# A graph network's rectified messages kept in PSUM instead of SBUF

### Which function is being tuned?

```python
for l in range(3):
    m_in = concatenate([x[dst], x[src], edge_attr], axis=1)      # 64 + 64 + 16
    m = relu(m_in @ msg_w[l] + msg_b[l])
    agg = segment_sum(m, dst, num_segments=n)
    x = relu(concatenate([x, agg], axis=1) @ upd_w[l] + upd_b[l])
...
msg = relu(x[src]) + EPS
e = exp(msg * t - seg_max[dst])
agg = segment_sum(msg * (e / denom[dst]), dst, num_segments=N)
return relu((agg + x) @ W1 + b1) @ W2 + b2
```

### Which lines change?

ScalarE writes the rectified messages to `psN[1]`, a PSUM bank of 128 x 512 float32 that the rounds do not use, and VectorE's scan reads them from there. There is one slot where `m` had two, so ScalarE waits for the scan of the unit before instead of the one two before. The tile `m` stays for the MLP.

```diff
@@ -554,8 +554,8 @@
                         act.wait_ge(pre_ready, done(w))
-                        act.wait_ge(s_ready, freed(w, 2))
-                        nc.scalar.activation(m[:, r, :], pre[:, r, :], ACT.Relu).then_inc(m_ready, 1)
+                        act.wait_ge(s_ready, freed(w, 1))
+                        nc.scalar.activation(psN[1][:, :], pre[:, r, :], ACT.Relu).then_inc(m_ready, 1)
@@ -1022,7 +1022,7 @@
                         dve.wait_ge(m_ready, done(w))
                         dve.wait_ge(s_turned, freed(w, 2))
-                        nc.vector.tensor_tensor_scan(sT[:, r, :], kept, m[:, r, :], sT[:, 1 - r, UE - 1:UE],
+                        nc.vector.tensor_tensor_scan(sT[:, r, :], kept, psN[1][:, :], sT[:, 1 - r, UE - 1:UE],
                                                      ALU.mult, ALU.add).then_inc(s_ready, 1)
```

### What did one profiled run look like?

The page is one execution under the profiler, slowest core; times in us unless marked ns, Lnnn a source line. Parts: engine busy times, 40 slices in busy tenths (PEclk is TensorE's granted clock), DMA queues, the critical chain, the costliest instruction groups (busy, mean ns, idle before and its releaser), DMA issues. The chain is left out here.

```text
span 8282.5 us, 169019 instructions
## 1 busy us (share of the span) xinstructions
PE 5573.8 (67%) x56993; PEld 4527.8 (55%) x56993; DVE 5736.4 (69%) x11454; ACT 1473.6 (18%) x2487; POOL 6179.9 (75%) x6087
## 2 busy tenths in 40 slices
PE   3688888887688888888588988888622222222224
PEld 2577777775577777777377777777422222222223
DVE  7577777776577777777477777777555555555555
ACT  0111111111111111111111111111122222222222
POOL 3777777777777777777677777777677777777775
PEclk9899999997899999999699999999655555555555
DMA  8344444443344444444244444444233333333332
GB/s 319 87 106 106 106 106 105 106 106 87 75 104 106 105 106 105 105 105 104 55 105 104 105 107 104 105 105 104 63 96 102 99 102 99 101 99 101 101 99 81
DMA packets 1398580, 866.55 MB, mean 105 GB/s; under 512 B 926267, under 2 KB 1178878, under 8 KB 1398398
## 3 DMA queue, kind: packets, MB, share of 16 engines
q1 hardware_dynamic: 940494, 298.49, 15.4%
q0 software_dynamic: 195312, 206.01, 13.6%
q10 hardware_dynamic: 262720, 361.38, 11.9%
HBM read 490.76 MB, written 374.34 MB: 104 GB/s over the span
## 5 line engine op out<-in xcount | busy, mean ns | idle before, releaser
L458 POOL DMA_INDIRECT G<-table,idx x5684 | 5784.0, 1018 | 1774.7 <-issue 1733.3
L728 PE MATMUL psN<-hot,parts 128*64 128x256 bf16 x43218 | 2691.1, 288 | 91.4 <-DVE hot L997 87.3
L728 PEld LDWEIGHTS psN<-hot,parts 128*64 128x64 bf16 x43218 | 2461.5, 117 | 261.0 <-DVE hot L997 116.9
L997 DVE TENSOR_SCALAR hot<-src,node_f 128x512 bf16<-128x512 int16 x7203 | 2253.8, 386 | 70.2 <-PE psN L728 10.1
L758 PEld LDWEIGHTS psB<-ident,G 128*128 128x128 f32 x4116 | 615.3, 227 | 1062.2 <-DMA G<-table,idx 678.9
L758 PE MATMUL psB<-ident,G 128*128 128x128 f32 x4116 | 744.2, 332 | 584.4 <-DMA G<-table,idx 582.6
L1025 DVE TENSOR_TENSOR_SCAN sT<-keep,sT,m 128x512 f32<-128x512 uint8 x588 | 755.5, 1285 | 458.3 <-ACT m L558 411.0
L1107 DVE TENSOR_TENSOR_SCAN big<-pre,big 128x512 f32<-128x512 f32 x196 | 251.9, 1285 | 921.4 <-ACT pre L622 921.4
L558 ACT ACTIVATE m<-pre 128x512 f32<-128x512 f32 x588 | 370.5, 630 | 2691.5 <-DVE pre L1021 2631.3
L1021 DVE TENSOR_TENSOR pre<-afill,psB 128x512 f32<-128x512 f32 x588 | 404.4, 688 | 580.8 <-PE psB L758 464.7
L1017 DVE TENSOR_TENSOR_SCAN afill<-keep,afill,psV 128x512 f32<-128x512 uint8 x588 | 746.1, 1269 | 31.2 <-PE psV L747 31.1
(11 more groups left out here) (142 smaller groups left out, 4050.4 us busy)
## 6 DMA issues: line engine op xcount, KB each, us to landing
V<-start_rows SPq DMA_DIRECT2D x1176, 128.0 KB
sums<-So ACTq DMA_DIRECT2D x1176, 128.0 KB
numden<-So ACTq DMA_DIRECT2D x392, 256.0 KB
G<-table,idx POOLq DMA_INDIRECT x5684
start_rows<-So ACTq DMA_DIRECT2D x32, 1617.0 KB, 12.0
keep<-keep_d SPq DMA_DIRECT2D x1568, 32.0 KB
maxima<-big ACTq DMA_DIRECT2D x196, 256.0 KB, 2.1
src_wide<-src_dense SPq DMA_DIRECT2D x147, 256.0 KB
```

Of the source, the lines that this page charges most:

```text
L458: pool.indirect_dma_start(out=G[:, j, k, h, :], out_offset=None, in_=table, in_offset=bass.IndirectOffsetOnAxis(ap=idx[:, j, 2 * k + h:2 * ...
L728: ins = pe.matmul(psN[0][h * D:(h + 1) * D, 0:2 * P], parts[:, c, a * D:(a + 1) * D], hot[:, q % 2, c - c0, h * 2 * P:(h + 1) * 2 * P], st ...
L997: ins = nc.vector.tensor_scalar(hot[:, q % 2, c - c0, :], src_16[:, :], node_f[:, c:c + 1], None, ALU.is_equal)
```

### How fast was the old version?

| | |
|---|---|
| profiled execution | 8284.3 us, span 8282.5 us, granted TensorE clock 0.796 |
| GpSimd (POOL) busy | 6179.9 us, 75% |
| VectorE (DVE) busy | 5736.4 us, 69% |
| TensorE (PE) busy | 5573.8 us, 67% |
| ScalarE (ACT) busy | 1473.6 us, 18% |
| data moved by DMA | 866.55 MB, mean 105 GB/s |

### What happened to the run time?

New time over old: 0.9777, so faster.

The kernel after takes 8092.44 us (median of 4 runs, 8091.39 to 8097.19), the kernel before 8275.58 us (median of 4 runs, 8272.69 to 8287.5): 183.1 us less, ratio 0.9777, 95% interval 0.976 to 0.9794.

A forecast was written before the change was run, and what follows sets the result against it. GpSimd's gathers were taken to bound the three rounds: 4116 of them at 947 instead of 990 ns save about 177 us, of which 172 us were taken, giving 8103 us, range 8085 to 8150.

The forecast's parts named there:

- GpSimd sets the pace of the rounds: In the three message rounds, GpSimd's back-to-back gathers set the time; the page's 5684 take 5784.0 us plus 1733.3 us issue.
- Long gathers start inside the scan that reads keep and the messages: Every long gather of the stretch read starts in the scan of keep and m; one took 1.39 us.
- The contrast by which the prediction cleared the other scan: A gather issued at the start of the other scan, same keep but second input in PSUM, took 0.95 us.
- It is the second input in SBUF: VectorE's m scan: its second SBUF input holds GpSimd up; the other side, keep or the scan's write, ends at 8290 us.
- The sum: The rounds' 4116 gathers go from 990 to 947 ns each, 4075 to 3898 us: about 177 us less, 172 taken.
- The 5 us that the forecast held back for gathers that stay long: In the rounds, 172 us taken of about 177, as few gathers may stay long or each round's drain is unchanged.
- TensorE is not the next bound: TensorE's 582.6 us of waiting for gathered rows, about 4 us a turn, leaves slack against 1.2 us a turn gained.
- ScalarE's single slot costs nothing: ScalarE's PSUM write and single slot cost nothing: VectorE finishes the scan before it starts the next sum anyway.

### Why was the prediction right?

The main cause: a scan of VectorE with both of its inputs in SBUF holds up the indirect gathers of GpSimd, which pace the three rounds; with one input in PSUM it doesn't. The gathers' busy time fell from 5784.0 to 5594.5 us, 189.5 us, and the profiled span from 8282.5 to 8090.8 us, 191.7 us; the measured medians fell by 183.1 us, from 8275.58 to 8092.44 us.

- **GpSimd sets the pace of the rounds.** Right. In six kernels of this study the span less the gathers' busy time was 2496 to 2503 us, while the spans went from 8078 to 8283 us. The shares of busy time don't show this (GpSimd 75%, VectorE 69%, TensorE 67%); that GpSimd's idle time is its own issue, 0.30 us between gathers, does.
- **Long gathers start inside the scan that reads keep and the messages.** Right. In 1040 us of a round, 91 of 803 gathers were over 1.0 us, all started in that scan, and each ended 0.75 to 0.76 us after it. With the messages in PSUM none of 122 that started in it was long. The contrast by which the prediction cleared the other scan (`afill`, whose second input is in PSUM) was weak, though its conclusion holds: the gather that it showed there started 0.01 us into the scan, and so early a gather isn't held by the scan with both inputs in SBUF either (none of 32 that started in its first 0.10 us was). What clears `afill` are the 423 gathers of the kernel before that started in its middle, none of which took over 0.96 us; of 460 in the middle of the other scan all did.
- **It is the second input in SBUF.** Right, and the step that most needed a run, for the change also made ScalarE's write shorter (630 to 602 ns) and took `m` out of SBUF. With the messages left in SBUF and keep put into PSUM in their place, the kernel took 8084.68 us (ratio 0.9775 to the kernel before), the same gain. With the old write to SBUF added in front of the new one, it took 8100.13 us (0.9793), although the chain from sum to scan was longer. With the other scan made to read both inputs from SBUF, the gathers started in that scan were long and most of the gain was gone: 8242.56 us. The Trainium skill says the same in "SBUF — State Buffer", section "Who interferes with whom": a VectorE instruction with two SBUF inputs contends with a GpSimd instruction that reads SBUF, and one with at most one SBUF input, outside the two-port modes, does not. The trace agrees (a gather reads its indices, `idx`, from SBUF): 1.246 us on average for the 616 gathers of the rounds that started in such a scan, 0.944 us for the 605 that started in the one with an input in PSUM.
- **The sum.** Right, a little low: 990 ns a gather in the rounds were to become 947, worth 177 us, of which 172 were forecast. Added up one by one, the 4116 gathers of the rounds took 4078.9 us before and 3891.3 us after (991 and 945 ns each), 187.6 us less. What they took beyond an undisturbed gather fell from 185.2 to 7.0 us, which is 178.2 us of it and the term of the sum. The 5 us that the forecast held back for gathers that stay long were in place: the 7.0 us are those, mostly gathers that started in VectorE's one-hot operations or its cast. The other 9.4 us were luck: an undisturbed gather took 946.0 ns in the profile before and 943.7 ns after, also 943.7 to 944.1 ns in the four other kernels, two of which kept a scan with both inputs in SBUF. Why it was shorter is not shown.
- **TensorE is not the next bound.** Right. Its wait for gathered rows only fell from 582.6 to 435.8 us, and even when a second write of ScalarE delayed every unit and that wait went to 138.0 us, the time rose by only 7.7 us (8092.44 to 8100.13).
- **ScalarE's single slot costs nothing.** Nothing shows a cost: a wait for the scan of the unit before does not appear among the waits of ScalarE, whose line is released by VectorE's sum (2468.7 of 2640.2 us; the rest is its own issue).

What the prediction left out is that a scan has no fixed price. A gather is held from where it starts to the end of the scan, so the price follows from how gathers and scans lie to each other. What the rounds' gathers took beyond an undisturbed one, for those that started in a scan with both inputs in SBUF, came to 185.0 us for the 588 scans before, 0.31 us each; with the messages of units 0 and 2 of each turn alone kept in SBUF, to 113.3 us for 294 scans, 0.39 us each, and the kernel took 8196.73 us; with the two SBUF inputs moved to the other scan, to 164.5 us for 588 scans, 0.28 us each.

### What carries over to other kernels?

When GpSimd issues one indirect transfer after the other and paces a kernel, look for instructions of it that are longer than their shortest kind, and ask which VectorE operation was running when they started. If that has two tensors in SBUF, put one of them, whichever is cheaper, into a free PSUM bank: here an engine at 18% writes it, and another 0.6 us in the chain of each unit cost 7.7 us in all. How much it gives is the sum of the excess over all such instructions, and it counts only as long as GpSimd stays the pace.

### What did the runs show of the hardware?

- The hold has sharp edges. In the rounds of the kernel before, 616 gathers started inside the scan with both inputs in SBUF. The 484 that started at least 0.10 us after its start and 0.20 us before its end all ended 0.75 to 0.77 us after it, and took up to 1.94 us, twice the usual time. The 100 that started later took 0.94 to 0.96 us. Nor were the 32 in its first 0.10 us held: there it was the scan that took longer, 1.348 us instead of 1.283 with a gather 0.093 us behind its start. With a gather 0.104 us behind, the scan took 1.283 us and the gather 1.936. With the two SBUF inputs moved to the other scan, the edges were the same (524 held gathers, ending 0.75 to 0.77 us after it).
- VectorE's int32 to int16 cast of the indices, 0.43 us with one input, holds gathers a little too: in the run with the second write of ScalarE, 20 of 830 gathers in the stretch of 1040 us started in it, and all were held, 1.046 us on average. The one-hots that follow, int16 to bf16 at 0.39 us, do so seldom: 347 gathers started in them, mean 0.948 us, and 12 took over 1.0 us.
- ScalarE's rectification of 128 x 512 float32 from SBUF took 630 ns into SBUF and 602 ns into PSUM. The Trainium skill, "ScalarE: Activation LUTs", section "Step-by-step: what each stage is for", says that PSUM is its faster destination; the trace agrees, by 28 ns. It was no part of the gain.
- The final stage's gathers, which no run was meant to change, took 1685 to 1705 us in the six kernels. Its last scan reads both inputs from one SBUF tile, float32 both, and in the kernel before 194 gathers started in it and took 1.951 us on average, all ending 0.75 to 0.77 us after it:

```profile
7010.54 1.26 DVE L1125 TENSOR_TENSOR_SCAN sT<-big,sT 128x512 f32<-128x512 f32 x1
7010.60 1.95 POOL L458 DMA_INDIRECT G<-table,idx  x1 [0.31 <-issue]
```

A difference of two stretches of that tile (`TENSOR_TENSOR`, 0.69 us) holds gathers as well: 195 started in it and took 1.058 us on average. So the hold needs neither a scan nor the byte-wide `keep`. Beyond an undisturbed gather, the stage's 1568 gathers took 221.5 us. An estimate from these rows is that up to this much is still to be had there; no run tried it.
